# An attention-pooling recommender on one core: weigh and add_up one pass later, next-group work spread over DVE's list, exp still ahead of the copy of the second chunk's keys

## The chip, the core and the metric

The kernel runs on one core of one Trainium2 chip. The metric is the device time of one execution in microseconds (us). A core has a matmul engine (PE), with weight loads shown apart as PEld, and four more engines that work at the same time: DVE for element-wise and reducing instructions, ACT for activations and copies, POOL, which here only starts the gathers of table rows, and SP, which starts the other transfers. Each engine runs its own list in order, and the lists wait for each other by counting semaphores.

## The reference

For each of 2048 users there are a target tag, and a history of up to 200 tags and artists, of which a length per user is valid. All tables have rows of E = 64 floats.

```
q    = tag_table[target_tag]
keys = tag_table[hist_tags] + artist_table[hist_artists]        # 200 x 64 a user
att_in = concat([q, keys, q - keys, q * keys])
h = prelu(att_in @ att_w0.T + att_b0, att_a0)                   # 80 wide
h = prelu(h @ att_w1.T + att_b1, att_a1)                        # 40 wide
score = where(t < seq_length, h @ att_w2.T + att_b2, -1e9)
hist_att = softmax(score) @ keys
feat = concat([user_emb, q, target_artist_emb, hist_att])
out = sigmoid(two prelu layers (128, 64) and one output of feat)
```

## The kernel before, in words

A first part (some 130 us) sorts the users by the number of history entries that need work and writes a combined table, bank, to memory. Then 16 groups of 128 users are processed, one user to a partition. A group is walked in passes of 8 slots, a slot being one history entry of each user; the number of passes of a group depends on its longest user. There are 120 passes, in which a pass is made of two chunks of 4 slots, k = 0 and k = 1, with buffers of their own. The chunks follow each other through the engines:

- POOL gathers the rows of bank for a chunk into got[k], 4 gathers a chunk (`L561`), 8 for each pass but a group's first, whose rows lie in a tile of their own, first_got. It can start the gathers for a chunk of the next pass as soon as DVE has summed this pass's chunk out of got[k] (the fill, below), so it is at most one pass ahead. The addresses are in stage, which SP fills from slot_rows.
- ACT's lift (`L648`, `L649`) copies half of the landed rows into keys, and waits for the landing. DVE's fill (`L1182`, two instructions) sums them pairwise, and DVE's product (`L1188`) multiplies the 4 keys with the query. Below, "fill" is the pair of `L1182` and "product" is `L1188`.
- PE transposes the chunk's keys and products (turn, `L802`, 4 instructions); ACT copies them out of PSUM (turn, `L638`, "the copy of the transposed keys"); PE runs layer 0 (`L808`) on top of a base that ACT has put there (`L624`); ACT makes its negative part (relu0, `L661`) and DVE the prelu (prelu0, `L1200` with 81x512); PE runs layer 1 (`L815`), ACT relu1 (`L665`), DVE prelu1 (`L1200` with 128x256), PE layer 2 (`L825`), which gives the chunk's scores.
- ACT's hold (`L633`) copies the chunk's keys into held, where the weighted sum reads them. held has two halves, for even and odd passes, and each half has one more slot for the sum so far.
- When both chunks of a pass are through, DVE masks the scores and takes the extreme with the one so far (scores, `L1216`, `L1219`); ACT's exp (`L669`) makes prob, and `L671` carries the extreme on. In the list of ACT the exp of a pass stands between hold and turn of chunk 1, in front of the copy of that chunk's transposed keys.
- DVE multiplies prob's column 0 with slot_times (`L1225`), all 8 slots and the sum so far with prob (weigh, `L1230`, part = held * prob), and reduces part to the new sum so far (add_up, `L1237`).

DVE also prepares the next group. setup_ids and setup_slots (`L1102` to `L1153`) turn the ids of the next group's users into codes; extract (`L1164` to `L1173`) takes the eight largest codes of each user (a search for the eight largest, a conversion, a match_replace that deletes them, a mask) and writes them as addresses into slot_rows, one pass of the next group at a time. Group 0 extracts its own later passes too, so it has two extractions in each pass. At the end of a group, finish (`L1243`, `L1247`) divides the sum; the last layers of a group (mlp_..., mhid, in_row, in_col, results) are run two groups later. look_ahead (`L347`, `L363`) reads the length of the next group and its slots from memory into registers.

The order on each engine is written out by hand, as one list for the first two passes of a group and a loop for the rest. DVE's list is what is changed; its loop before, from line 1365 on, is

```
fill_next(0, g, i)
prelu0(1, i - 1)
extract(g + 1, i - first, 1)
prelu1(1, i - 1)
fill_next(1, g, i)
prelu0(0, i)
scores(i - 1, g, r, i - 1 - first)
...
weigh(i - 1, g, i - 1 - first)
prelu1(0, i)
add_up(i - 1)
```

so chunk 1 of a pass is finished while chunk 0 of the next one is started.

Of the kernel before, what the change touches and what calls it, by code (L numbers as in the profile page):

```python
# [8 lines left out]
ALU = mybir.AluOpType  # L9
# [3 lines left out]
P = 128  # L13
# [16 lines left out]
def program(nc, hist, own, user_table, tag_table, artist_table, a_w0, a_b0, a_a0, a_w1, a_b1, a_a1,  # L30
# [29 lines left out]
    with ExitStack() as ctx:  # L60
# [106 lines left out]
        slot_times = sb("slot_times", [P, 2 * PASSES])  # L167
# [203 lines left out]
        def half(g, r, n, extra=0):  # L371
            col = (g % 2) * (REGION // 2) + r // 2 + n * (PASS // 2) + extra // 2
            return nc.s_assert_within(col, 0, REGION - PASS // 2,
                                      skip_runtime_bounds_check_because="a group has at most PASSES passes")

        def cell(g, n):
            col = (g % 2) * PASSES + n
            return nc.s_assert_within(col, 0, 2 * PASSES - 1,
# [214 lines left out]
        def _(act):  # L593
# [332 lines left out]
        def _(dve):  # L926
# [140 lines left out]
            for n, ahead in enumerate((s_masked, s_sum, s_carried, s_slots, s_slots_0, s_top, s_whole, s_cut, s_placed,  # L1067
# [29 lines left out]
            def setup_ids(g):  # L1097

                by_table = [x[:, :].rearrange("p (n t) -> p n t", n=2) for x in (group_row, some)]
# [5 lines left out]
                    .then_inc(s_minus, 1)  # L1105
                dve.wait_ge(s_within, g + 1)
# [3 lines left out]
                                         ALU.min, ALU.is_gt).then_inc(s_some, 1)  # L1110
                dve.wait_ge(s_minus, 2 * g + 1)
                dve.scalar_tensor_tensor(minus[:, :], group_row[:, 0:IDS], -float(N), minus[:, :], ALU.max, ALU.add) \
                    .then_inc(s_minus, 1)
                dve.wait_ge(s_some, g + 1)
                dve.tensor_tensor(coded[:, 0:T], some[:, T:IDS], stamp[:, :], ALU.mult).then_inc(s_joined, 1)
                dve.tensor_tensor(coded[:, T:IDS], some[:, 0:T], stamp[:, :], ALU.mult).then_inc(s_joined, 1)
                dve.scalar_tensor_tensor(both[:, :], some[:, 0:T], 1.0, some[:, T:IDS], ALU.mult, ALU.mult,
# [8 lines left out]
            def setup_slots(g, into, r):  # L1126
# [20 lines left out]
                dve.tensor_copy(slot_times[:, bass.ds(cell(g, 0), 1)], copies[:, :])  # L1147
# [8 lines left out]
            def extract(g, n, into):  # L1156
# [9 lines left out]
                dve.reg_add(made, made, 1)  # L1166
                dve.wait_ge(s_planned, 1)
# [6 lines left out]
                                  ALU.bitwise_and).then_inc((s_slots_0, s_slots)[into], 1)  # L1174

# [45 lines left out]
            def weigh(i, g, n):  # L1221
# [3 lines left out]
                dve.tensor_tensor(prob[:, 0:1], prob[:, 0:1], slot_times[:, bass.ds(cell(g, n), 1)], ALU.mult) \  # L1225
                    .then_inc(s_timed, 1)
# [221 lines left out]
```

## Time and profile before

| what | value |
| --- | --- |
| time before, median of 3 runs | 1552.6 us (1548.59 to 1557.15) |
| profiled execution, its own time | 1550.34 us |
| its span | 1548.5 us |
| PE busy | 1124.1 us, 73% of the span |
| DVE busy | 1091.9 us, 71% |
| POOL busy | 918.4 us, 59% |
| ACT busy | 770.3 us, 50% |
| mean granted clock of PE | 0.607 |

The busy times are sums over stages that differ: the preparation up to about 130 us, group 0, the middle of the other groups, and the changes of group. The span is what the hardware profiler saw between the first and the last instruction; the execution's own time is 1.84 us longer. A granted clock of 0.5 is the lower of PE's two levels, 1.2 GHz; 1.0 is the higher, 2.4 GHz.

### The profile page before, as it was taken

What the parts mean: (1) busy time and instruction counts of PE and PEld (TensorE: products, weight loads), DVE (VectorE), ACT (ScalarE), POOL (GpSimd) and SP (SyncE); (2) the same over time, 40 slices, a digit from 0 to 9 for tenths busy, and PEclk for the clock granted to TensorE, in tenths of its full rate; (3) what the DMA queues carried; (4) which work ended last, traced back from release to release, by engine and by line L of the source; (5) the groups of instructions that cost most, each with busy time, mean ns of one, the idle gap of its engine ahead of it and who ended that gap; (6) DMA issues with size and microseconds to landing.
All of it is one profiled execution on the core that took longest, in us unless ns stands there. A gap on an engine that the chain in (4) does not pass through costs nothing. (4 is left out here: it accounts for less than half of the span.)

```text
span 1548.5 us, 22824 instructions
## 1 busy us (share of the span) xinstructions
PE 1124.1 (73%) x3593; PEld 569.1 (37%) x3594; DVE 1091.9 (71%) x3135; ACT 770.3 (50%) x2086; POOL 918.4 (59%) x967
## 2 busy tenths in 40 slices
PE   0014888869969878868877969879686969677655
PEld 0002343334434434434444434434343434334332
DVE  3816778677777777768767777677777777767765
ACT  2402555545545555554555545545454545455442
POOL 7733776657757746756766647657474647455510
PEclk9999555555565565565555565555556565666675
DMA  7881111411211111111111101112021102011110
GB/s 274 220 308 20 26 25 24 32 18 27 29 25 25 28 24 22 25 29 22 26 30 22 33 15 26 30 19 34 15 35 18 31 15 36 15 28 30 27 16 3
DMA packets 83747, 66.16 MB, mean 43 GB/s; under 512 B 60118, under 2 KB 66902, under 8 KB 82966
## 3 DMA queue, kind: packets, MB, share of 16 engines
q0 software_dynamic: 31232, 35.52, 13.0%
q1 hardware_dynamic: 51730, 24.05, 6.1%
q10 hardware_dynamic: 772, 6.47, 1.0%
q14 instruction: 11, 0.09, 0.0%
q8 instruction: 2, 0.03, 0.0%
HBM read 53.82 MB, written 18.04 MB: 46 GB/s over the span
## 5 line engine op out<-in xcount | busy, mean ns | idle before, releaser
L561 POOL DMA_INDIRECT got<-bank,stage x832 | 796.3, 957 | 518.4 <-issue 248.1
L808 PE MATMUL p<-keys_t,w_keys 128*81 128x512 f32 x480 | 454.8, 1049 | 44.8 <-ACT keys_t L638 44.5
L802 PE MATMUL p_t<-ident,keys 128*128 128x128 f32 x960 | 250.4, 412 | 157.7 <-DVE keys L1188 157.7
L825 PEld LDWEIGHTS p_s<-w,hid 128*128 128x128 f32 x960 | 224.5, 299 | 285.0 <-issue 285.0
L815 PE MATMUL p_1s<-hid,w 81*64 81x256 f32 x960 | 255.3, 622 | 6.3 <-DVE hid L1200 6.3
L661 ACT ACTIVATE neg<-p 81x512 f32<-81x512 f32 x240 | 141.6, 590 | 218.4 <-PE p L808 217.8
L802 PEld LDWEIGHTS p_t<-ident,keys 128*128 128x128 f32 x960 | 179.3, 223 | 170.1 <-DVE keys L1188 169.9
L1200 DVE SCALAR_TENSOR_TENSOR hid<-neg,coslopes,p 81x512 f32<-81x512 f32 x240 | 177.4, 739 | 59.1 <-ACT neg L661 58.6
L825 PE MATMUL p_s<-w,hid 128*128 128x2 f32 x960 | 194.2, 307 | 26.1 <-DVE hid L1200 25.0
L638 ACT ACTIVATE keys_t<-p_t 128x512 f32<-128x512 f32 x240 | 141.0, 588 | 90.1 <-PE p_t L802 90.1
L1200 DVE SCALAR_TENSOR_TENSOR hid<-neg,coslopes,p_1s 128x256 f32<-128x256 f32 x240 | 114.3, 476 | 95.0 <-ACT neg L665 95.0
L808 PEld LDWEIGHTS p<-keys_t,w_keys 128*81 128x81 f32 x480 | 80.3, 226 | 216.9 <-issue 216.9
L633 ACT ACTIVATE held<-keys 128x256 f32 x240 | 98.9, 412 | 116.5 <-DVE keys L1188 110.8
L1182 DVE SCALAR_TENSOR_TENSOR keys<-got,pair 128x64 f32<-128x64 f32 x416 | 98.6, 278 | 70.0 <-ACT keys L649 69.5
L1237 DVE TENSOR_REDUCE held<-part 128x585 f32 x120 | 142.1, 1184 | 0.0
L624 ACT ACTIVATE p<-c_q 81x512 f32 (+1 forms) x240 | 141.2, 588 | 0.0
L1188 DVE TENSOR_TENSOR keys<-keys,query 128x256 f32<-128x256 f32 x240 | 102.3, 426 | 32.9 <-DVE keys L1182 2.8
L665 ACT ACTIVATE neg<-p_1s 128x256 f32<-128x256 f32 x240 | 91.6, 382 | 60.3 <-PE p_1s L815 60.2
L1230 DVE TENSOR_TENSOR part<-held,prob 128x585 f32<-128x585 f32 x120 | 92.5, 771 | 37.5 <-DVE prob L1225 37.5
L648 ACT ACTIVATE pair<-slot_pair 128x2 f32 x240 | 48.1, 200 | 127.2 <-issue 78.0
L815 PEld LDWEIGHTS p_1s<-hid,w 81*64 81x64 f32 x960 | 70.4, 195 | 79.1 <-issue 44.8
L1164 DVE MAX8 top<-codes 128x8 f32<-128x400 f32 x137 | 77.9, 568 | 1.1 <-issue 0.4
(169 smaller groups left out, 850.7 us busy)
## 6 DMA issues: line engine op xcount, KB each, us to landing
got<-bank,stage POOLq DMA_INDIRECT x832, 2.4
bank<-main SPq DMA_DIRECT2D x2, 3104.0 KB
group_row<-sorted_rows SPq DMA_DIRECT2D x17, 204.0 KB
stage<-slot_rows SPq DMA_DIRECT2D x208, 2.0 KB
row_sb<-hist SPq DMA_DIRECT2D x4, 800.0 KB, 27.7
bank<-tag_table SPq DMA_DIRECT2D x1, 3125.0 KB
bank<-artist_table SPq DMA_DIRECT2D x1, 3125.0 KB
main<-tag_table ACTq DMA_DIRECT2D x1, 3104.0 KB
```

Of the source, the lines that this page charges most:

```text
L561: pool.indirect_dma_start(out=tile[k][:, t, :], out_offset=None, in_=bank, in_offset=bass.IndirectOffsetOnAxis(ap=by[k][:, t:t + 1].bitcas ...
L624: act.activation(p_0[k][0:X0, :].rearrange("x (t b) -> x t b", b=P), c_q[:, bass.ds(g % 2, 1), :].broadcast_to([X0, CHUNK, P]), ACT.Copy)
L633: act.activation(held[:, bass.ds((i % 2) * (PASS + 1) + k * CHUNK, CHUNK), 0:E], keys[k][:, :, E:P], ACT.Copy) \
L638: act.activation(keys_t[k][:, :], p_t[k][:, :], ACT.Copy).then_inc(s_keys_t[k], 1)
L661: act.activation(neg_0[k][:, :], p_0[k][0:X0, :], ACT.Relu, scale=-1.0).then_inc(s_neg0[k], 1)
L802: mm = pe.transpose(p_t[k][:, t * P:(t + 1) * P], keys[k][:, t, :], ident[:, :])
L808: pe.matmul(p_0[k][0:X0, :], w_keys[:, :], keys_t[k][:, :], start=False, stop=True, skip_group_check=True).then_inc(s_l0[k], 1)
L815: mm = pe.matmul(p_1[k][s * HALF_P:(s + 1) * HALF_P, :], w_1[:, :], by_parity[:, s], start=True, stop=True)
L825: mm = pe.matmul(p_s[:, c:c + 2], hid_1[k][:, t * P // 2:(t + 2) * P // 2], w_2[:, :], start=True, stop=True)
L1188: dve.tensor_tensor(keys[k][:, :, 0:E], keys[k][:, :, E:P], asked.broadcast_to([P, CHUNK, E]), ALU.mult) \
L1200: dve.scalar_tensor_tensor(hid, neg, coslope, x, ALU.mult, ALU.add).then_inc(done, 1)
L1237: dve.tensor_reduce(so_far, part[:, :, :].rearrange("p t e -> p e t"), AX_X, ALU.add).then_inc(s_sum, 1)
```

## The change

Only DVE's list, one wait of ACT and some set-up change. The parts:

- weigh and add_up of a pass stand one pass later: behind the product of chunk 0 of the pass after the next one, with prelu0 of chunk 1 between them. The part buffer and the sum keep their places; ACT's hold now waits for weigh (s_part) where it waited for add_up (s_sum).
- The product with slot_times, which is 1 in all passes of a group but the first, is made only for the first pass (times).
- extract is split in two: extract_top (the search) stands in the loop behind the fill of chunk 1, extract_rows (the rest) behind the scores.
- setup_ids is split in five parts that stand at several places of the first two passes of a group: setup_signs (`L1102`, `L1104`), setup_some (`L1107`), setup_ids (`L1112`), setup_stamps (`L1115`, `L1116`) and setup_codes (`L1117` to `L1123`).
- look_ahead moves from ahead of prelu1 of the group before to behind it.
- ACT's list is as before, the exp ahead of the copy of chunk 1's transposed keys.

The diff, cut:

```diff
@@ hold, on ACT @@
                 if not isinstance(i, int):
-                    act.wait_ge(s_sum, i)
+                    act.wait_ge(s_part, i)
@@ setup @@
-            def setup_ids(g):
+            def setup_signs(g):
+            def setup_some(g):       # some
+            def setup_ids(g):        # minus
+            def setup_stamps(g):     # coded, twice
+            def setup_codes(g):
...
-            def extract(g, n, into):
+            def extract_top(g, into):
...
+            def extract_rows(g, n, into):
...
+            def times(i, g):
+                dve.wait_ge(s_planned, 1)
+                dve.wait_ge(s_prob, i + 1)
+                dve.tensor_tensor(prob[:, 0:1], prob[:, 0:1], slot_times[:, bass.ds(g % 2, 1)], ALU.mult) \
+                    .then_inc(s_timed, 1)
+
+            def weigh(i, g):
                 weighed = held[:, bass.ds((i % 2) * (PASS + 1), PASS + 1), :]
...
-                dve.wait_ge(s_timed, i + 1)
+                dve.wait_ge(s_timed, g + 1)
@@ group @@
                 fill_first(0, g, first)
                 if before:
+                    weigh(older_pass, g - 1)
                     prelu0(1, first - 1)
-                look_ahead(g)
+                    add_up(older_pass)
+                setup_signs(g + 1)
                 if before:
                     prelu1(1, first - 1)
+                look_ahead(g)
                 fill_first(1, g, first)
+                setup_some(g + 1)
                 prelu0(0, first)
...
                     scores(first - 1, g - 1, r_ago, n_ago)
+                setup_ids(g + 1)
...
-                if before:
-                    weigh(first - 1, g - 1, n_ago)
...
                 prelu1(0, first)
-                if before:
-                    add_up(first - 1)
 
                 fill_next(0, g, second)
...
+                if before:
+                    weigh(first - 1, g - 1)
                 prelu0(1, first)
                 if before:
+                    add_up(first - 1)
                     finish(g - 1, first)
...
-                setup_ids(g + 1)
+                setup_stamps(g + 1)
                 prelu1(1, first)
                 fill_next(1, g, second)
+                setup_codes(g + 1)
                 prelu0(0, second)
                 scores(first, g, r, 0)
...
-                weigh(first, g, 0)
                 prelu1(0, second)
+                times(first, g)
                 extract(g + 1, 0, 1)
-                add_up(first)
...
+                dve.reg_mov(past, first)
                 with dve.If(end > second + 1):
                     with dve.Fori(first + 2, end) as i:
+                        dve.reg_add(past, past, 1)
                         fill_next(0, g, i)
+                        weigh(i - 2, g)
                         prelu0(1, i - 1)
-                        extract(g + 1, i - first, 1)
+                        add_up(i - 2)
                         prelu1(1, i - 1)
                         fill_next(1, g, i)
+                        extract_top(g + 1, 1)
                         prelu0(0, i)
                         scores(i - 1, g, r, i - 1 - first)
+                        extract_rows(g + 1, i - first, 1)
                         if not before:
                             extract(0, i + SOON, 0)
-                        weigh(i - 1, g, i - 1 - first)
                         prelu1(0, i)
-                        add_up(i - 1)
```

Three places of DVE's list, as the two programs have it. The first is the start of the loop for the third and later passes of a group. Before, the fill and product are followed by prelu0 of chunk 1 (hid, 81x512) and the whole extraction:

```order
L1182 SCALAR_TENSOR_TENSOR keys<-got,pair 128x64 x2
L1188 TENSOR_TENSOR keys<-keys,query 128x4x64
L1200 SCALAR_TENSOR_TENSOR hid<-neg,coslopes,p 81x512
L1164 MAX top<-codes 128x8
L1165 ISA
L1169 CAST top_int<-top 128x8
L1170 MATCH_REPLACE codes<-top,codes 128x400
L1173 ISA
L1173 TENSOR_SCALAR slot_rows<-top_int 128x8
L1200 SCALAR_TENSOR_TENSOR hid<-neg,coslopes,p_1s 128x256
```

After it, at the same place (the product is now line 1207, prelu 1219, weigh 1253, add_up 1260):

```order
L1201 SCALAR_TENSOR_TENSOR keys<-got,pair 128x64 x2
L1207 TENSOR_TENSOR keys<-keys,query 128x4x64
L1250 REGISTER_ALU
L1253 ISA
L1253 TENSOR_TENSOR part<-held,prob 128x585
L1219 SCALAR_TENSOR_TENSOR hid<-neg,coslopes,p 81x512
L1259 REGISTER_ALU
L1260 ISA
L1260 TENSOR_REDUCE held<-part 128x65
L1219 SCALAR_TENSOR_TENSOR hid<-neg,coslopes,p_1s 128x256
```

weigh has moved ahead of prelu0, add_up between prelu0 and prelu1, and the extraction is gone from here. The second place is the first pass of a group, from prelu0 of the old group's chunk 1 on. Before, look_ahead (lines 347 and 363) comes ahead of prelu1 (p_1s):

```order
L1200 SCALAR_TENSOR_TENSOR hid<-neg,coslopes,p 81x512
L347 ISA
L347 TENSOR_LOAD first_pass
L347 ISA x2
L1285 ISA
L363 TENSOR_LOAD rest_even
L363 ISA x2
L1200 SCALAR_TENSOR_TENSOR hid<-neg,coslopes,p_1s 128x256
L1182 SCALAR_TENSOR_TENSOR keys<-first_got,pair 128x64 x2
L1188 TENSOR_TENSOR keys<-keys,query 128x4x64
```

Afterwards it comes behind prelu1 and ahead of the fill of chunk 1, and setup_some follows the product:

```order
L1219 SCALAR_TENSOR_TENSOR hid<-neg,coslopes,p_1s 128x256
L347 ISA
L347 TENSOR_LOAD first_pass
L347 ISA x2
L1308 ISA
L363 TENSOR_LOAD rest_even
L363 ISA x2
L1201 SCALAR_TENSOR_TENSOR keys<-first_got,pair 128x64 x2
L1207 TENSOR_TENSOR keys<-keys,query 128x4x64
L1105 SCALAR_TENSOR_TENSOR some<-within,group_row 128x400
L1219 SCALAR_TENSOR_TENSOR hid<-neg,coslopes,p 81x512
```

The two register loads have changed sides of prelu1, and one setup instruction stands between the product and prelu0. The third place is the second pass of a group, from in_col (the placing of an older group's results) to the copy of zeros into held. Before:

```order
L1272 TENSOR_SCALAR in_col<-col_ids,home_cur,result 128x16
L1200 SCALAR_TENSOR_TENSOR hid<-neg,coslopes,p 81x512
L1243 ISA
L1243 RECIPROCAL inv_sum<-held 128x1
L1247 TENSOR_SCALAR feat<-held,inv_sum 128x64
```

Afterwards:

```order
L1295 TENSOR_SCALAR in_col<-col_ids,home_cur,result 128x16
L1253 ISA
L1253 TENSOR_TENSOR part<-held,prob 128x585
L1219 SCALAR_TENSOR_TENSOR hid<-neg,coslopes,p 81x512
L1260 ISA
L1260 TENSOR_REDUCE held<-part 128x65
L1266 ISA
L1266 RECIPROCAL inv_sum<-held 128x1
L1270 TENSOR_SCALAR feat<-held,inv_sum 128x64
```

weigh and add_up of the old group's last pass now stand around prelu0, directly ahead of the reciprocal that reads their sum.

## Rows read from the trace of the kernel before

**Rows 1.** Windows of single passes: length, busy us (count) by engine, clock, DMA.

```profile
core 0: us, PE busy (x) PEld busy (x) DVE busy (x) ACT busy (x) POOL busy (x), PEclk, DMA share, GB/s
...
839.50:849.55 10.05, 9.36 (x30) 4.75 (x28) 7.43 (x21) 5.93 (x17) 7.58 (x9) 0.50 0.15 27
...
900.19:915.37 15.18, 8.88 (x35) 4.86 (x36) 11.12 (x38) 7.30 (x22) 4.20 (x5) 0.66 0.05 9
915.37:929.75 14.38, 9.42 (x31) 4.36 (x29) 12.04 (x39) 5.84 (x16) 7.59 (x9) 0.62 0.09 16
```

**Rows 2.** Timeline, two places: start, us, engine, line, operation, [idle before <-releaser].

```profile
840.51 0.94 POOL L561 DMA_INDIRECT got<-bank,stage  x1 [0.30 <-issue]
840.87 0.77 DVE L1230 TENSOR_TENSOR part<-held,prob 128x585 f32<-128x585 f32 x1 [0.32 <-DVE prob L1225]
...
620.15 0.20 ACT L648 ACTIVATE pair<-slot_pair 128x2 f32 x1 [1.03 <-DMA got<-bank,stage]
...
621.27 0.43 DVE L1188 TENSOR_TENSOR keys<-keys,query 128x256 f32<-128x256 f32 x1
621.33 1.18 POOL L561 DMA_INDIRECT got<-bank,stage  x1 [0.30 <-DVE keys L1182]
```

**Rows 3.** The gathers: tile got on POOL, whole run.

```profile
L561 POOL DMA_INDIRECT got<-bank,stage x832: 938/944/1534, 129.1 to 1509.7; - x167
```

**Rows 4.** Windows of L1216 (scores): group 0; group 3's middle; sum of groups 1 to 12.

```profile
164.01:284.13 120.12, 1.66 (x12) 0.53 0.18 25
591.66:677.00 85.34, 1.21 (x8) 0.56 0.17 29
...
sum 631.86, DVE 9.41; mean DVE 0.78
```

**Rows 5.** Windows of L1216: sum over the 15 changes of group.

```profile
sum 604.23, DVE 6.88; mean DVE 0.46
```

**Rows 6.** Timeline of one flat pass, the waits around the fill of chunk 0.

```profile
841.80 0.29 ACT L649 ACTIVATE keys<-got 128x128 f32<-128x128 f32 x1
841.95 1.18 DVE L1237 TENSOR_REDUCE held<-part 128x585 f32 x1
...
843.05 0.47 DVE L1182 SCALAR_TENSOR_TENSOR keys<-got,pair 128x64 f32<-128x64 f32 x2
...
844.13 1.12 PE L802 MATMUL p_t<-ident,keys 128*128 128x128 f32 x4 [0.47 <-DVE keys L1188]
...
848.89 0.74 DVE L1200 SCALAR_TENSOR_TENSOR hid<-neg,coslopes,p 81x512 f32<-81x512 f32 x1 [0.69 <-ACT neg L661]
```

**Rows 7.** Lines of DVE, whole run: busy us, mean ns, idle before <-releasers.

```profile
L1230 DVE TENSOR_TENSOR part<-held,prob 128x585 f32<-128x585 f32 x120 | 92.5, 771 | 37.5 <-DVE prob L1225 37.5
L1164 DVE MAX8 top<-codes 128x8 f32<-128x400 f32 x137 | 77.9, 568 | 1.1 <-issue 0.4
L1170 DVE MATCH_REPLACE8 codes<-top,codes 128x400 f32<-128x400 f32 x137 | 76.5, 559 | 0.0
...
L1225 DVE TENSOR_TENSOR prob<-prob,slot_times 128x1 f32<-128x1 f32 x120 | 19.3, 160 | 48.1 <-ACT prob L669 47.5 <-issue 0.6
```

**Rows 8.** Timeline of one change of group (first and second pass).

```profile
897.39 0.48 DVE L1200 SCALAR_TENSOR_TENSOR hid<-neg,coslopes,p_1s 128x256 f32<-128x256 f32 x1 [2.53 <-ACT neg L665]
...
906.66 0.20 ACT L648 ACTIVATE pair<-slot_pair 128x2 f32 x1 [2.63 <-issue]
...
910.26 0.36 DVE L1102 TENSOR_SCALAR within<-places,group_row 128x200 f32<-128x200 f32 x1
...
910.82 0.63 DVE L1107 SCALAR_TENSOR_TENSOR some<-within,group_row 128x400 f32<-128x400 f32 x1
...
911.86 0.35 DVE L1115 TENSOR_TENSOR coded<-some,stamp 128x200 f32<-128x200 f32 x1
...
923.24 0.48 DVE L1182 SCALAR_TENSOR_TENSOR keys<-got,pair 128x64 f32<-128x64 f32 x2
...
924.33 1.12 PE L802 MATMUL p_t<-ident,keys 128*128 128x128 f32 x4 [4.20 <-DVE keys L1188]
```

More of the change, by code:

```diff
@@ L166, in program @@
         slot_pair = sb("slot_pair", [P, REGION])
-        slot_times = sb("slot_times", [P, 2 * PASSES])
+        slot_times = sb("slot_times", [P, 2])
         uq = sb("uq", [P, P])
@@ L373, in half @@
             return nc.s_assert_within(col, 0, REGION - PASS // 2,
[L374 to L378, printed above, removed]
                                       skip_runtime_bounds_check_because="a group has at most PASSES passes")
@@ L1064, in _ @@
             dve.tensor_scalar(neg_mb_1[:, :], mb_1[:, :], -1.0, None, ALU.mult).then_inc(s_wprep, 1)
-            for n, ahead in enumerate((s_masked, s_sum, s_carried, s_slots, s_slots_0, s_top, s_whole, s_cut, s_placed,
+            for n, ahead in enumerate((s_masked, s_part, s_sum, s_carried, s_slots, s_slots_0, s_top, s_whole, s_cut, s_placed,
                                        *s_summed, *s_first_summed)):
@@ L1113, in setup_ids @@
                     .then_inc(s_minus, 1)
+            def setup_stamps(g):
+                dve.wait_ge(s_planned, 1)
                 dve.wait_ge(s_some, g + 1)
@@ L1146, in setup_slots @@
                 dve.wait_ge(s_planned, 1)
-                dve.tensor_copy(slot_times[:, bass.ds(cell(g, 0), 1)], copies[:, :])
+                dve.tensor_copy(slot_times[:, bass.ds(g % 2, 1)], copies[:, :])
                 dve.tensor_scalar(slot_open[:, bass.ds(column(g, r, 0), 1)], copies[:, :], 0.0,
@@ L1166, in extract @@
                 dve.reg_add(made, made, 1)
+            def extract_rows(g, n, into):
+                left = (codes_0, codes)[into]
                 dve.wait_ge(s_planned, 1)
@@ L1174, in extract @@
                                   ALU.bitwise_and).then_inc((s_slots_0, s_slots)[into], 1)
+            def extract(g, n, into):
+                extract_top(g, into)
+                extract_rows(g, n, into)
             def fill(k, tile, done, count, g, i):
@@ L1219, in scores @@
                 dve.tensor_reduce(least[:, :], score[:, :], AX_X, ALU.min).then_inc(s_least, 1)
-            def weigh(i, g, n):
+            def times(i, g):
+                dve.wait_ge(s_planned, 1)
+                dve.wait_ge(s_prob, i + 1)
+                dve.tensor_tensor(prob[:, 0:1], prob[:, 0:1], slot_times[:, bass.ds(g % 2, 1)], ALU.mult) \
+                    .then_inc(s_timed, 1)
+            def weigh(i, g):
                 weighed = held[:, bass.ds((i % 2) * (PASS + 1), PASS + 1), :]
@@ L1277, in mlp_place @@
                 dve.tensor_tensor(results[:, :], results[:, :], pm_home, ALU.add).then_inc(s_placed, 1)
-            from_, until, next_until, slots, next_slots, ago, ago_slots = (
+            from_, until, next_until, slots, next_slots, ago, ago_slots, past = (
                 dve.alloc_register(name)
-                for name in ("from_", "until", "next_until", "slots", "next_slots", "ago", "ago_slots"))
+                for name in ("from_", "until", "next_until", "slots", "next_slots", "ago", "ago_slots", "past"))
             def look_ahead(g):
@@ L1381, in _ @@
             dve.reg_mov(slots, first_slots(dve, 0))
+            setup_signs(0)
+            setup_some(0)
             setup_ids(0)
+            setup_stamps(0)
+            setup_codes(0)
             setup_slots(0, 0, dve.snap(slots, min_val=0, max_val=PASS - LEAD))
@@ L1390, in _ @@
             first, _, _ = bounds(dve, from_, until, slots)
-            n_ago, r_ago = last_pass()
+            n_ago, r_ago, older_pass = last_pass()
+            weigh(older_pass, GROUPS - 1)
             prelu0(1, first - 1)
+            add_up(older_pass)
             mlp_prelu0(GROUPS - 2)
@@ L1397, in _ @@
             mlp_home(GROUPS - 2)
-            weigh(first - 1, GROUPS - 1, n_ago)
+            weigh(first - 1, GROUPS - 1)
             mlp_result(GROUPS - 2)
```

15 lines of the change are left out of this document (7 added, 8 removed).

## The prediction

> **What bounds the kernel now.** I read the busy time of single passes first. A full pass in the middle of a group takes 10.05 us; in it PE is busy 9.36, DVE 7.43, ACT 5.93 and POOL 7.58 us [rows 1]. No engine looks full, but POOL's busy time leaves out the 0.30 us that it spends between two gathers [rows 2]: eight gathers of 0.944 us [rows 3] with eight such gaps make 9.96, say 10.0 us. So POOL's gathers alone want 10.0 us for a full pass, and the loop of the other engines needs just as long, by coincidence. At the change of groups it is otherwise: the two passes there take 15.18 and 14.38 us, with DVE busy 11.12 and 12.04 of them, and POOL only 4.20 and 7.59 [rows 1].
>
> Next I added up the passes by kind, from the starts of the instruction that makes the scores. Group 0's stretch has 12 such starts in its row, the last at the edge, so 11 intervals in 120.12 us, 10.92 each; with the last of the group 12. (Group 0 does a second extraction in each pass.) The 62 intervals in the middle of groups 1 to 12 take 631.86 us, 10.19 each: most are 10.05, but in group 3, where POOL fell behind once, 8 intervals took 85.34 us, 10.67 each [rows 4]. The 15 changes of group, with the passes around them, take 604.23 us [rows 5].
>
> Then the timeline of one flat pass, to see which wait ends last. DVE ends add_up at 843.13 and only then starts the fill at 843.05 (starts overlap ends by some 0.08), though ACT's copy for it was done at 842.09. PE has finished layer 2 at 843.66 and idles 0.47 us before the transposes at 844.13, which wait for that fill [rows 6]. That is DVE's order, not DVE's load.
>
> **The flat loop.** The change takes weigh (0.771) and add_up (1.18) from the end of the pass, and puts them behind the next fill and its product; the product with slot_times (0.160, with 48.1 us of idle time ahead of 120 of them and 37.5 behind) stays only once in a group [rows 7]. The fill can then start at 842.12, as soon as ACT's copy is done, 0.93 earlier. PE takes the transposes when layer 2 ends, not when the keys are ready: about 843.52 for 844.13 (PE's starts, too, overlap ends a little), so 0.6 of the 0.93 is left. The rest of the half pass has to keep up with that: weigh now stands between the product and prelu0 of chunk 1, but its 0.77 us lie beside 1.1 us of transposes, so layer 1 follows them without a gap. Hold of chunk 0 now waits for weigh, ends some 0.5 us before the transposes do, and costs nothing. add_up lies beside layer 1 and ACT's relu. The search for the eight largest moves behind the second fill, into DVE's wait for relu0, which was 0.69 us at 848.89 [rows 6]; the search is 0.57 [rows 7], so it just fits; if it did not, 0.1 us per pass would be lost. Its rest goes behind the scores, where DVE waited for the exp. ACT's order doesn't change: exp still comes ahead of the copy of chunk 1's keys, so the second half is as before. The compute loop would so need 10.05 - 0.6 = 9.45 us.
>
> It won't get it for long. POOL needs 10.0, and it may fetch only one pass ahead, so each group gets about two passes at 9.45 until the landings are late (a gather lands some us behind its issue). From there POOL is the bound, and then its own rate counts. Here the trace has a surprise: a gather that starts while DVE is inside a TENSOR_TENSOR with both inputs in SBUF doesn't run until that ends. At 620.15 ACT's lift waits for a landing; the product of that fill starts 1.12 us later, at 621.27, and the gather due at 621.33 takes 1.18 instead of 0.94. A gather that has begun isn't disturbed: the one at 840.51 takes 0.94 with weigh starting at 840.87 [rows 2]. When passes follow the landings, this phase repeats, since landing, lift, fill and product are at fixed distances and the gathers are 1.25 apart. One hold of 0.24 in a pass gives 10.24, one in each half 10.48; weigh directly behind the product falls between two gathers. The bounds are 10.0 (no hold) and group 3's 10.67, which has weigh in a worse place and two late passes; I take 10.3, nearest to one hold.
>
> The Trainium skill, page "SBUF — State Buffer", section "Who interferes with whom", has the rule for this: such an instruction of DVE shares a port with GpSimd, and whichever is issued first blocks the other for its whole length. The trace agrees for DVE first (1.18 us); for the gather first it does not, since weigh at 840.87 still took 0.77.
>
> So of the 62 intervals, two in each of groups 1 to 11 and one in group 12 (23) go at 9.45, and 39 at 10.3: 217.4 + 401.7 = 619.1, against 631.86: **-12.8**. If POOL's rate were 10.0: 607.4, -24.5; at 10.67: 633.5, +1.7.
>
> **Group 0.** DVE is the bound of its pass, with the second extraction between scores and prelu1. Leaving out weigh with its wait and add_up there (0.77 + 0.31 + 1.18) and taking in the rest of the first extraction (0.56 for the match_replace [rows 7] and three tiny ones, an estimate of 0.85) makes the fill earlier by about 1.4; weigh ahead of prelu0 takes 0.35 back; 10.92 - 1.05 = 9.9, so POOL's 10.3 counts: 12 x -0.6 = **-7.4** (bounds: -3.0 at 10.67, -11 at 10.0).
>
> **The change of groups.** Two steps pull apart. In the first pass, look_ahead now stands between prelu1 and the fill of chunk 1. It was hidden in the 2.53 us in which DVE waited ahead of 897.39; now it is open. It reads two registers; ACT reads four between its last copy and its lift at 906.66, which takes 2.63 us, so 1.3 for two [rows 8]. prelu1 itself comes 0.8 earlier (the fill before it no longer waits for add_up). That leaves the fill of chunk 1 some 0.5 late; setup_some (0.63 [rows 8]) then stands ahead of prelu0, where DVE's wait for ACT takes up part of it. The scores come about 0.6 later, and ACT, which keeps the exp ahead of its copy, hands that on to the copy, to layer 0, and so to the lift at 906.66: +0.6. DVE's idle time before the fill at 907.09 grows by what was taken out ahead of it; it isn't used.
>
> In the second pass DVE has no idle time left up to the fill at 923.24. Out go weigh (0.77 and about 0.25 of wait; the mean over all is 37.5 / 120 = 0.31 [rows 7]), add_up (1.18) and the four first steps of the setup (910.26 to 911.86 [rows 8], 1.6); in come the weigh and add_up of the pass before (1.95) and a wait between add_up and the reciprocal, an estimate of 0.2: 3.8 - 2.15 = 1.65 less. With the 0.6 that is 1.0 earlier at the fill of 923.24; PE waits 4.20 us for it at 924.33 [rows 8], but layer 1 behind that also waits for prelu0, which now has weigh ahead of it: some 0.45 goes back. Net -0.5 for each of 15: **-7.5**. Bounds: -1.0 each (-15) if layer 1 isn't held up, +0.9 each (+13.5) if the delay of the first pass comes through and PE's clock, granted in full for part of that pass (0.66 on the mean [rows 1]), isn't granted there.
>
> **Sum.** -12.8 - 7.4 - 7.5 = -27.7 on the profiled execution's 1550.3, which is 1522.6. Before's median is 2.3 above that execution, so the forecast is 1525.
>
> **The rivals.**
> - No hold, POOL at 10.0: -24.5 - 11 - 10 gives about 1507. For it: flat passes of before, as at 840.51, run without a hold. Against: those passes aren't bound by landings, and group 3's are.
> - The groups' changes lose 0.9 instead of winning 0.5: -20.2 + 13.5, about 1546. [...] Against: DVE's list up to 923.24 is plainly shorter.
> - Slower: POOL falls behind at once and every full pass runs at group 3's 10.67. 62 x 10.67 - 631.86 is +29.7, with -3 and -7.5 about 1572. For it: the loop does get faster than POOL, and that is all that group 3 needed. Against: part of the holds there are weigh's, at its old place. It decides from 10.5 on: 62 x (10.5 - 10.19) = 19 eats the other two terms.
> - The waits form again at other places and nothing moves, 1552: the new list has the same work but for 104 tiny products. Against: PE's 0.47 us is seen to end with the fill.
> - A gather first holds DVE. The flat pass would keep weigh waiting up to 0.94 us ahead of prelu0, 9.45 becomes 10.4, only the changes of group win: about 1550. Against: the mean of 120 weighs is 0.771, as long as the one at 840.87. That rule is the second half of the skill's section.
>
> **How the numbers follow.** Forecast as worked out 0.45 (by itself 1514 to 1538), no hold 0.17, changes that lose 0.15, slower by holds 0.11, nothing moves 0.07, gather first 0.03, unforeseen 0.02. The range leaves out the slow case and what is below the bounds' sum: 1503 to 1557. A measurement of this kernel can tell some 0.5% (7.8 us) from no change: runs of before differ by that much. Faster by more than that: 0.45 + 0.17 + a fifth of the third case and half of the unforeseen, 0.66. Same: the rest of the third, nothing moves, gather first, less a share that falls on either side, 0.19. Slower 0.15.
>
> **What the profile after would show.** Flat passes: the transposes begin at the end of layer 2, no idle time for DVE keys; ACT's lift waits for the DMA of got instead; POOL's waits for DVE keys shrink, gathers over 1.0 us become more frequent, at the products. Interval 9.4 to 9.6 for about two passes of a group, then 10.2 to 10.5. Group 0 at 10.3. Change of group: the fill of chunk 1 in the first pass about 0.5 later against prelu1, three passes together shorter by 0.5. I am wrong if intervals stay at 10.05 with PE still waiting for keys (nothing moved), if they stand at 10.6 from a group's third pass on (holds), or if the 15 changes take more than 604 us.

## The result, and the profile after

The changed kernel takes 1545.49 us in the median of 20 runs (1538.33 to 1550.6), the one before 1554.95 (1546.64 to 1559.29, 20 runs). The ratio is 0.9946, with a 95% interval of 0.9932 to 0.9960: by the ratio 8.4 us faster. The forecast was 1525, some 28 us faster. The direction was right and the size was off by a factor of three.

The page of the changed kernel begins so; its span is 5.7 us shorter:

```profile
span 1542.8 us, 22689 instructions
...
PE 1142.9 (74%) x3593; PEld 584.2 (38%) x3594; DVE 1093.1 (71%) x3032; ACT 763.5 (49%) x2086; POOL 922.8 (60%) x967
```

The windows between the starts of scores (now `L1235`) answer to [rows 4] and [rows 5]. The rows are group 0's 11 intervals; the sum over the middle of groups 1 to 12; over the 15 changes of group; then, of these changes, the intervals up to a group's first scores, and those from there to its second (group 14 has only two passes, so one interval is in both); last, the interval ahead of a group's last one, groups 1 to 12:

```profile
169.02:282.28 113.26, 1.65 (x11) 1.00 0.19 26
...
sum 628.55, DVE 9.28; mean DVE 0.77
...
sum 603.35, DVE 6.66; mean DVE 0.44
...
sum 415.35, DVE 4.54; mean DVE 0.30
...
sum 203.46, DVE 2.26; mean DVE 0.15
...
sum 135.29, DVE 1.79; mean DVE 0.15
```

The same last three sums in the kernel before:

```profile
sum 401.72, DVE 4.70; mean DVE 0.31
...
sum 218.52, DVE 2.33; mean DVE 0.16
...
sum 125.59, DVE 1.83; mean DVE 0.15
```

And the landings of the gathers in the kernel before, from the view of tile got in [rows 3]:

```profile
DMA to landing us min/median/max: 2.3/2.4/6.5
```

So group 0 won 120.12 - 113.26 = 6.9 us (7.4 were forecast for 12 intervals), the middle of the groups 3.3 (12.8), the changes of group 0.9 (7.5). The second passes won 15.1 and the way to a group's first scores lost 13.6. The remaining difference between these 11 us and the span's 5.7 lies mostly ahead of group 0: the first gather started 4.9 us later than in [rows 3] (134.0 for 129.1). That part varies from execution to execution, by as much in kernels that don't differ there: in the experiments below it starts at 128.7 in a4_oldplace, which prepares as the changed kernel does, and at 135.1 in b1_loads, which prepares as the one before.

The single passes of group 5 show where the middle's gain went (length, busy us and counts of PE, PEld, DVE, ACT, POOL, clock, DMA share, GB/s):

```profile
823.45:832.96 9.51, 9.27 (x30) 4.72 (x28) 7.38 (x21) 5.94 (x17) 7.35 (x8) 0.50 0.16 28
832.96:842.52 9.56, 9.32 (x30) 4.72 (x28) 7.56 (x21) 6.09 (x17) 7.15 (x8) 0.50 0.14 24
842.52:852.50 9.98, 9.45 (x30) 4.78 (x28) 7.54 (x20) 5.97 (x17) 7.54 (x9) 0.50 0.16 27
...
872.71:883.85 11.14, 9.50 (x29) 4.80 (x28) 7.54 (x20) 5.83 (x16) 5.45 (x6) 0.50 0.26 46
```

Two passes at 9.5, then POOL's pace, and at the end a pass of 11.14, where the kernel before has 9.81 in this group. Of these intervals ahead of a group's last one, 11 of 12 are over 11 us in the changed kernel, and 3 (11.20, 11.48 and 12.30) in the one before. Group 0 has such an interval too, just behind the 11 that were summed: 14.93 us, and 14.17 before. The timeline at these places:

```profile
836.98 1.09 PE L797 MATMUL p_t<-ident,keys 128*128 128x128 f32 x4
...
854.92 0.20 ACT L643 ACTIVATE pair<-slot_pair 128x2 f32 x1 [0.74 <-DMA got<-bank,stage]
...
877.44 0.94 POOL L556 DMA_INDIRECT got<-bank,stage  x1 [0.30 <-issue]
881.26 0.20 ACT L643 ACTIVATE pair<-slot_pair 128x2 f32 x1 [1.62 <-DMA got<-bank,stage]
882.85 1.12 PE L797 MATMUL p_t<-ident,keys 128*128 128x128 f32 x4 [1.07 <-DVE keys L1207]
...
893.01 0.48 DVE L1201 SCALAR_TENSOR_TENSOR keys<-first_got,pair 128x64 f32<-128x64 f32 x2 [1.19 <-issue]
```

At 836.98 the transposes follow layer 2 with no idle time, where [rows 6] has 0.47: the wait is gone. At 854.92 ACT waits for the landing: POOL is the bound. At 881.26 it waits 1.62 for the last chunk of the group, whose last gather was issued at 877.44 and landed at 881.06; that is 3.6 us, where the median landing is 2.4. At 893.01 look_ahead is in the open, with 1.19 us of "issue" ahead of the fill of chunk 1.

### The profile page after: what moved, and what is told of

Its sections match the earlier page's. It is cut to its first block, busy times and chain, and to the rows that moved or that the text cites. A ratio compares the mean times of both kernels' runs of the same rounds, so it can differ in the third digit from the quotient of the medians.

```text
span 1542.8 us, 22689 instructions
## 1 busy us (share of the span) xinstructions
PE 1142.9 (74%) x3593; PEld 584.2 (38%) x3594; DVE 1093.1 (71%) x3032; ACT 763.5 (49%) x2086; POOL 922.8 (60%) x967
## 4 chain that ended last, share of the span: by engine, by line
DMA 26%; issue 17%; DVE 16%; POOL 10%; PE 9%; ACT 4%; SPq 4%; DVEq 4%; ACTq 3%; POOLq 0%
DMA got<-bank,stage 17%; POOL got L556 10%; DMA stage<-slot_rows 8%; PE p L803 4%; DVE hid L1219 3%; DVE keys L1201 2%; DVE top L1175 2%; PE p_1s L810 1%; SPq L438 1%; DVE held L1260 1%; PE p_t L797 1%; ACTq L359 1%; DMA first_stage<-slot_rows 1%; DVE part L1253 1%; PE p_s L820 1%
## 5 line engine op out<-in xcount | busy, mean ns | idle before, releaser
L803 PE MATMUL p<-keys_t,w_keys 128*81 128x512 f32 x480 | 460.7, 1062 | 42.2 <-ACT keys_t L633 42.1
L797 PE MATMUL p_t<-ident,keys 128*128 128x128 f32 x960 | 255.0, 418 | 114.3 <-DVE keys L1207 107.1
L820 PEld LDWEIGHTS p_s<-w,hid 128*128 128x128 f32 x960 | 235.0, 311 | 257.9 <-issue 257.8
L810 PE MATMUL p_1s<-hid,w 81*64 81x256 f32 x960 | 259.5, 631 | 36.4 <-DVE hid L1219 35.4
L820 PE MATMUL p_s<-w,hid 128*128 128x2 f32 x960 | 199.0, 312 | 7.8 <-DVE hid L1219 7.7
```

Source lines behind the costliest of these rows:

```text
L797: mm = pe.transpose(p_t[k][:, t * P:(t + 1) * P], keys[k][:, t, :], ident[:, :])
L803: pe.matmul(p_0[k][0:X0, :], w_keys[:, :], keys_t[k][:, :], start=False, stop=True, skip_group_check=True).then_inc(s_l0[k], 1)
L810: mm = pe.matmul(p_1[k][s * HALF_P:(s + 1) * HALF_P, :], w_1[:, :], by_parity[:, s], start=True, stop=True)
L820: mm = pe.matmul(p_s[:, c:c + 2], hid_1[k][:, t * P // 2:(t + 2) * P // 2], w_2[:, :], start=True, stop=True)
```

## The experiments

All ratios are to the kernel before, from runs on the same chip.

**a1_loads, b1_loads: the loads of the next group's heads and ids later.** On SP, in the changed kernel and in the one before, the second pass's load of addresses goes ahead of them:

```diff
+                load_pass(1)
                 sp.wait_ge(s_planned, 1)
                 sp.wait_ge(s_uq_turned, groups)
...
                 load_heads(g + 1)
...
                 load_group_row(g + 1)
-                with sp.Fori(first + 1, end) as i:
...
+                with sp.If(end > first + 2):
+                    with sp.Fori(first + 2, end) as i:
+                        load_pass(i - first)
```

> The changed kernel, with one edit on SP: the loads of the next group's heads (uq, query) and of its group_row are issued behind the stage loads of a group's second pass, not ahead of them. In the changed kernel the last gathered chunk of group 5 landed at 881.06, 3.6 us after the issue of its last gather (877.44), where the one before took 2.4, and ACT's lift waited 1.62 us for it; the three loads were issued at 877.74, 878.36 and 878.95. Theory A (the loop is bound by POOL's gathers, and what the first passes of a group win is given back at its end because these loads delay the last landing): the interval ahead of a group's last falls from 11.1 to 11.8 to about 10.1, about -1.2 us in each of some 13 groups, -12 to -16 us, so a ratio to the kernel before of about 0.985. Rival (the last chunk is late by POOL's own order, or the end of the group is bound elsewhere): the intervals stay, ratio 0.9946 as for the changed kernel.

> The kernel before, with the same edit on SP's loads. In the kernel before the lift of that chunk waited only 0.02 us at 887.00, since the loop of the other engines was itself at that pace. Theory A (these loads cost only where the loop is ahead of POOL): -0 to -4 us, ratio 0.997 to 1.0. Rival (the loads delay any group's end): as much as in the changed kernel, -12 to -16 us, ratio about 0.991.

Measured: 0.9949 (0.9930 to 0.9968) and 1.0007 (0.9986 to 1.0028). The middle of the groups went from 628.55 to 626.70 in the changed kernel. These loads do not make the last chunk late: theory A's second half falls. What the landings of all chunks then showed is told in the expectation of a6_spread.

**a2_look: look_ahead moved into DVE's idle time.**

```diff
                 if before:
                     prelu1(1, first - 1)
-                look_ahead(g)
                 fill_first(1, g, first)
...
                 prelu1(0, first)
+                look_ahead(g)
```

> The changed kernel, with one edit on DVE: look_ahead stands behind prelu1 of chunk 0 in a group's first pass, ahead of the fill that waits 4 to 5 us for ACT, not ahead of the fill of chunk 1. Theory B (look_ahead's 1.19 us ahead of that fill at 893.01 goes through to the end of the pass, which was costed at +0.6 a group): the 15 first passes get 0.6 to 1.2 us shorter each, -9 to -18 us, ratio 0.983 to 0.989; the passes in which PE's clock was the lower one (16.5 us and more) may become as short as the others. Rival (the first pass is bound by another chain, PE's query work and ACT's own look_ahead): less than -3 us, ratio 0.993 to 0.995.

Measured: 0.9849 (0.9816 to 0.9883), 15 us less than the changed kernel. The windows up to the first scores are back at what they were before the change (401.72), and in the view by lines the idle time ahead of the first fills, 17.9 us of "issue" in the changed kernel, is gone:

```profile
sum 401.50, DVE 4.68; mean DVE 0.31
```

```profile
L1201 DVE SCALAR_TENSOR_TENSOR keys<-first_got,pair 128x64 f32<-128x64 f32 x64 | 15.3, 279 | 11.0 <-ACT keys L644 10.1 <-issue 0.8
```

So look_ahead's place cost 13.9 us, 0.92 for each change of group on the mean. It isn't the same in all: in five groups, which take 28.05 to 28.31 up to their first scores in the changed kernel, the edit takes off 1.7 us each; in nine, at 26.87 to 27.45, 0.5 each.

**a5_both: both edits.**

> The changed kernel with both edits, SP's loads and DVE's look_ahead. By theories A and B together -21 to -34 us against the changed kernel, ratio 0.973 to 0.981. If the two hide each other (POOL's chain sets the start of the next group's passes either way), the ratio is that of the better of the two alone.

Measured: 0.9854 (0.9820 to 0.9888), as a2_look alone, which fits a1_loads.

**a6_spread, b6_spread: empty slots read different rows.** A slot without an entry has code 0, so that all 128 partitions fetched row 0:

```diff
-                dve.tensor_copy(top_int[:, :], top[:, :]).then_inc(s_whole, 1)
+                dve.tensor_scalar(top_int[:, :], top[:, :], pad_row[:, 0:1], None, ALU.max).then_inc(s_whole, 1)
```

pad_row is 97 times the partition. In these two kernels an entry of a single row with a number below pad_row reads pad_row in place of its own, so that their sums are not the reference's; a8_look_spread and later kernels avoid it by an offset in the codes.

> The changed kernel, in which a slot that has no history entry left reads a row of bank of its partition's own (row 97 times the partition) and not row 0, the same for all; such slots weigh nothing in the sum. The trace showed the last chunk of every group landing 3.3 to 4.2 us after its last gather's issue, also where no other load was near (the last of group 13 at 1466.14: 3.73; the median of all is 2.45), and in group 0, whose users differ most, the last five chunks at 2.87, 3.26, 4.28, 5.87 and 6.43. Theory C (late because most of the 128 reads of such a gather hit one row): these landings fall to about 2.4, the interval ahead of a group's last from 11.1-11.8 to 10.0-10.6, some -1.2 us in each of 13 groups and -3 in group 0, -15 to -19 us in all, ratio 0.983 to 0.986. Rival (late because of what follows on the queue or the end of the burst): nothing, 0.9946.

> The kernel before, with the same edit of the rows that empty slots read. Theory C: the landings fall as well, but its loop was not waiting for them (the lift at 887.00 waited 0.02), so only the last pass of some groups and group 0 get shorter: 0 to -5 us, ratio 0.997 to 1.0. If the kernel before gains as much as the changed one (-15 us, 0.990), then its ends of groups were bound by the same landings, and the change had not brought the wait out.

Measured: 0.9789 (0.9760 to 0.9818) for the changed kernel, by the ratios 24 us less than without the edit, and 0.9989 (0.9972 to 1.0006) for the one before. The windows of the changed kernel with the edit (group 0, the middle, the changes, the interval ahead of the last), and the landings in its view of tile got:

```profile
167.84:280.27 112.43, 1.65 (x11) 0.50 0.14 26
...
sum 614.12, DVE 9.26; mean DVE 0.77
...
sum 603.88, DVE 6.64; mean DVE 0.44
...
sum 119.63, DVE 1.76; mean DVE 0.15
```

```profile
DMA to landing us min/median/max: 2.3/2.5/3.9
```

The longest landing falls from 6.5 in the kernel before to 3.9. In the changed kernel's own trace 19 of the 208 chunks land more than 3 us after their last gather's issue, the latest 6.4; with the edit 3 do. The 12 intervals ahead of a group's last go from 135.29 to 119.63, 11.3 to 10.0 each, and the middle's 628.55 becomes 614.12; the changes of group stay. The interval of group 0 that was 14.93 becomes 10.64, another 4.3 us. In a8_look_spread, where each entry keeps its own row, the 12 intervals are as short (120.25). In the kernel before the same edit is worth nothing that can be told in the time. Its trace shows that the late landings cost it a little too: group 0's interval falls from 14.17 to 10.89 and the 12 intervals from 125.59 to 122.17, but the second passes take 221.77 instead of 218.52; why they do was not looked for. Most of its loop was late enough for the late landings. Theory C stands.

**a3_three, b3_three: three gathers a chunk.**

```diff
-        LANDED = 16 * CHUNK
+        LANDED = 16 * (CHUNK - 1)
...
-                        for t in range(CHUNK):
+                        for t in range(CHUNK - 1):
                             gather(got, stage, k, t, s_got)
```

> The changed kernel with three gathers for a chunk and not four (the fourth slot of each chunk is left out: it stays zero, so the scores and sums are not the reference's; every other instruction runs as before). POOL then needs 7.5 us for a pass. This shows the pace of the other engines' loop alone, which was forecast at 9.45 us for a full pass in the middle of a group, and group 0's at 9.9. If the step of the forecast on the loop is right, all 62 passes go at 9.4 to 9.6 and the time falls by some 25 to 30 us against the changed kernel (ratio about 0.977). If something else than POOL held the later passes at 10.0, they stay there.

> The kernel before with three gathers for a chunk and not four (same part left out). If its loop is at 10.05 us by DVE's order and not by POOL, its flat passes stay at 10.05, and only group 3's stretch at 10.5 to 10.7 and some ends of groups go down: -5 to -8 us, ratio 0.995 to 0.997. If POOL was what held it, the passes go below 10.0.

Measured: 0.9561 (0.9529 to 0.9593) and 0.9949 (0.9931 to 0.9967). Passes of group 3 of the changed kernel with three gathers:

```profile
571.69:581.20 9.51, 9.27 (x30) 4.72 (x28) 7.38 (x20) 5.92 (x17) 6.10 (x6) 0.50 0.12 21
...
637.85:647.37 9.52, 9.28 (x30) 4.72 (x28) 7.39 (x21) 5.93 (x17) 4.98 (x6) 0.50 0.26 50
```

The same group of the kernel before with three gathers:

```profile
593.63:603.70 10.07, 9.36 (x30) 4.74 (x28) 7.43 (x21) 5.92 (x17) 5.66 (x6) 0.50 0.12 20
```

The loop alone does run at 9.5 up to the group's end, and the old one at 10.07. Group 0's 11 intervals take 109.22 us, 9.93 each, where the forecast had 9.9 for DVE's list. The gain is larger than expected: the middle falls by 45.3 us, to 583.26. Of these, 21 are in the 12 intervals ahead of a group's last, which go from 11.3 to 9.5: with POOL ahead, the late last landings are covered too.

**a4_oldplace: weigh and add_up at the end of their own pass again.**

```diff
                 if before:
-                    weigh(older_pass, g - 1)
                     prelu0(1, first - 1)
-                    add_up(older_pass)
...
                 extract(g + 1, 1, 1)
+                weigh(first, g)
+                add_up(first)
...
                         fill_next(0, g, i)
-                        weigh(i - 2, g)
                         prelu0(1, i - 1)
-                        add_up(i - 2)
...
+                        weigh(i - 1, g)
                         prelu1(0, i)
+                        add_up(i - 1)
```

> The changed kernel with the loop's part undone: weigh and add_up stand at the end of the same pass again (weigh ahead of prelu1 of chunk 0, add_up behind it, ahead of the next fill); the rest of the change stays, the single product with slot_times, the split search and the new first two passes among it. If the 0.6 us of a pass came from where weigh and add_up stand, the first full passes of a group go back from 9.5 to 9.9-10.05 us. If POOL and the late last landing are what bounds a group from its third full pass on, that costs little in the end: 0 to +6 us against the changed kernel, ratio 0.994 to 0.999. If the place is worth its 0.6 in every pass, +35 us, ratio about 1.017.

Measured: 1.0214 (1.0182 to 1.0247), slower than both kernels; I had expected next to nothing. A flat pass, group 0's 11 intervals, the middle and the second passes:

```profile
841.38:851.27 9.89, 9.36 (x30) 4.78 (x28) 7.21 (x20) 5.89 (x17) 7.45 (x9) 0.50 0.15 27
...
164.01:290.01 126.00, 1.67 (x12) 0.53 0.16 23
...
sum 633.78, DVE 9.39; mean DVE 0.78
...
sum 226.90, DVE 2.26; mean DVE 0.15
```

The flat passes behaved as expected: 9.89, some 0.4 of the 0.55 us are the place of weigh and add_up, the rest what else the change moved, and the middle loses only 5 us. But group 0 loses 12.7 us, and the second passes 23.4: there DVE has next to no idle time between the scores and the next fill, where the pair now stands. (This kernel is not the one before again: its group 0 takes 126.00 for 120.12, since the rest of the first search also stands behind the scores. The second pass holds two such pairs in this kernel, that of the old group's last pass and its own, so 23.4 is more than the move alone.) The sizes are thus upper bounds; that the pair's place counts most in the passes that DVE bounds is what they show.

**a8_look_spread, a9_best: what the runs point to.** a8 has look_ahead late and the rows spread; a9 moves ACT's look_ahead as well:

```diff
-                look_ahead(g)
-                with act.Fori(first + 1, end) as i:
...
+                one(first + 1, True)
+                look_landed(g)
+                with act.If(end > first + 2):
+                    with act.Fori(first + 2, end) as i:
+                        one(i)
```

where one(i) is the old body of the loop, with two of the register loads behind relu0 in its first turn, and look_landed the other two.

> The changed kernel with look_ahead behind prelu1 of chunk 0 and with the empty slots' rows spread over bank; here each entry keeps its own row and only empty slots are spread, with no instruction more in the loop. The two gains were measured apart at 0.9849 and 0.9789 against 0.9946. If they lie at different places (the first pass of a group; the last landing of a group) they add up: 0.9946 - 0.0097 - 0.0157, about 0.969, some 1505 us. If the earlier first pass only runs into POOL's chain, 0.976 to 0.979.

> The same, and ACT's look_ahead, whose four register loads stood ahead of the second pass's lift and showed as 2.62 us of idle time at 902.63, moved behind relu0 of that pass (two loads) and behind the pass (two). By the same reading as for DVE's: most of 2.6 us for each of 15 groups, -25 to -39 us more, ratio 0.944 to 0.953. Rival: the second pass is bound by DVE's list up to the fill of the third (3.3 us of PE's wait at 919.43), so an earlier lift wins less than 1 us a group, ratio 0.960 to 0.969.

Measured: 0.9730 (0.9700 to 0.9759), 1512.16 us, a little less than the sum of the two; and 0.9480 (0.9451 to 0.9509), 1474.57 us, faster than both kernels. In a9 the way to the first scores, and the second passes:

```profile
sum 364.32, DVE 4.69; mean DVE 0.31
...
sum 203.34, DVE 2.28; mean DVE 0.15
```

364.32 against 405.27 in a8 is 2.7 us for each of 15 groups: all of ACT's register loads lay on the path.

**b10_act_spread: the kernel before with the edits that don't depend on the change.**

> The kernel before, with the two edits that do not depend on the change: ACT's look_ahead moved into the second pass, and the empty slots' rows spread over bank (each entry keeps its own row). DVE's list stays that of before, look_ahead included. This says what the change is worth once the waits that hid it are gone: the last kernel, the changed one with the same edits and DVE's look_ahead moved, stands at 0.948. If DVE's new order is worth what the forecast summed, and more with the spread rows (-28 us and up), this kernel stands at 0.966 to 0.980. If those two edits alone make the gain, it stands at 0.948 to 0.953.

Measured: 0.9723 (0.9696 to 0.9750). Between it and a9_best DVE's order (with look_ahead in idle time) is worth 0.948 / 0.9723 = 0.975, some 38 us. The windows of b10 (group 0, the middle, the changes of group as a whole, the second passes) and, for a9, the first three:

```profile
162.27:283.17 120.90, 1.65 (x12) 0.54 0.14 25
...
sum 627.96, DVE 9.33; mean DVE 0.78
...
sum 566.82, DVE 6.97; mean DVE 0.46
...
sum 219.27, DVE 2.42; mean DVE 0.16
```

```profile
168.45:280.64 112.19, 1.63 (x12) 1.00 0.15 26
...
sum 614.69, DVE 9.31; mean DVE 0.78
...
sum 552.71, DVE 6.82; mean DVE 0.45
```

Group 0 -8.7, the middle -13.3, the changes of group -14.1, of which the second passes make -15.9; the first passes come out even (364.32 and 363.76), since DVE's look_ahead is out of their way. So the forecast's terms (-7.4, -12.8, -7.5) are there or exceeded once the two waits that hid them are gone. That the middle is so near is partly luck: -12.8 came from a rate of 10.3, and most passes now run at about 10.0.

## Why the prediction was right about the mechanism and wrong about the size

**The wait removed** (right). PE's 0.47 us ended with the fill, as the forecast read it, and the loop's own pace is 9.5 us (forecast 9.45), shown free of POOL by a3_three. Group 0's term was right as well (6.9 measured over 11 intervals, 10.30 each), in part by luck: nine of the 11 took 10.1 to 10.3, the last one 11.5. The clock bears on these passes as well: in b1_loads, with the old order of DVE, they took 10.24, at a granted clock of 0.67 where [rows 4] has 0.53. In the changed kernel the matmuls of group 0 ran at the lower level (last section), so its gain doesn't come from there.

**"From there POOL is the bound, and then its own rate counts"** (the step that failed first). The rate itself was better than I took: 10.0 in most passes, not 10.3 (two passes of 11.75, in groups 3 and 6, bring the mean to 10.15). The holds behind DVE's product that I expected once in each pass stayed rare, 68 of 832 gathers took over 1.0 us (44 before), and the mean gather is 963 ns for 957 before. But the 62 intervals were then summed as if every landing came as late as any other. The last chunks of a group land 3.3 to 4.2 us after their issue (in group 0 up to 6.4), since the slots of users who have no entries left all read one row; the old loop reached them just when they had landed, the new one stands waiting. 12 intervals at 11.3 and not 10.0 is 15.7 us, and a6_spread gave 14.4 of them back in the middle. Against the kernel before (125.59) they lost 9.7 us, which is the missing -9.5 of this term.

**"+0.6" for the first pass** (too small on the mean). look_ahead behind prelu1 cost 0.92 a group, 13.9 us, by a2_look. I had let an earlier prelu1 pay for half of it. Against the kernel before, nine of the groups take 0.66 us more up to their first scores, as forecast, and five take 1.57 more. In these five the first scores came 16.5 to 16.7 us behind the last ones of the group ahead, in most others 15.5. The same 10 us of one of the five and of one of the others (the third column from the end is the granted clock), and in each the feature matmuls that begin with uq and those that make c_q (start, us):

```profile
890.00:900.00 10.00, 8.71 (x35) 5.05 (x33) 5.71 (x17) 5.70 (x19) 1.92 (x2) 0.67 0.06 10
993.50:1003.50 10.00, 7.12 (x35) 3.72 (x33) 5.73 (x17) 5.59 (x19) 1.91 (x2) 0.84 0.06 10
```

```profile
892.61 0.64 PE L855 MATMUL p_m<-uq_t,mw 128*128 x2
898.78 0.70 PE L842 MATMUL p_q<-uq_t,w_q 128*81 x2
...
996.12 0.39 PE L855 MATMUL p_m<-uq_t,mw 128*128 x2
1001.50 0.44 PE L842 MATMUL p_q<-uq_t,w_q 128*81 x2
```

In the first, the granted clock is 1.0 only from 893.7 to 897.1 and 0.5 around it, so that both pairs fall outside; in the second it is 1.0 from 996.1 to 1002.9, and both fall inside. The forecast had the clock as a bound of this term. In both PE had just had much the same idle times (1.07 us ahead of 882.85, 1.16 ahead of 986.37). With look_ahead moved, none of the five is that long in a2_look. Why its place shortened the stretch at the full clock, and what decides in which groups, was not tried and stays open.

**The second pass** (right): -15.1 in 15 passes, -1.0 each. The net of the change of groups, -0.5 each, became -0.06, since the first pass, at +0.91, took nearly all of it.

**The rivals.** "No hold" gave the right rate for POOL and the wrong time (1507). "The groups' changes lose 0.9" came out at 1546, close to the measured time, but with the wrong terms: the changes were neutral, and the loss lay in the middle, which won 3.3 where this rival had 12.8. "Nothing moves", "slower by holds" and "gather first" did not come.

## What to carry to other kernels

A shorter loop is worth its time only up to the next thing that it will wait for, so read the transfers' tail and not their median: the 2.4 us of the median hid landings of 3.3 to 6.4 us, at the one place where the loop now arrives earlier. Indices of padding that all point at one row make such a tail; spreading them cost nothing that could be told here (0.9989 in the kernel that gained nothing by it). Where an instruction moves out of a hidden wait, price it in full at its new place: look_ahead cost 0.92 of its 1.19 us, and the same kind of loads on ACT, which the change left where they were, 2.7 us a group.

## What the runs showed of the hardware

A gather whose 128 reads mostly hit one row lands late: up to 6.5 us after its issue. With the rows spread, at the same number of reads and bytes, the longest landing is 2.9 in a9_best, 3.9 in a6_spread, and 3.0 in the kernel before with spread rows:

```profile
DMA to landing us min/median/max: 2.3/2.4/3.0
```

A cast of 8 columns from f32 to int32 on DVE can wait for a gather that has begun. In the changed kernel:

```profile
842.25 0.94 POOL L556 DMA_INDIRECT got<-bank,stage  x1 [0.30 <-issue]
842.78 0.41 DVE L1184 CAST top_int<-top 128x8 int32<-128x8 f32 x1
...
862.47 0.94 POOL L556 DMA_INDIRECT got<-bank,stage  x1 [0.30 <-issue]
862.66 0.17 DVE L1184 CAST top_int<-top 128x8 int32<-128x8 f32 x1
```

The first cast starts 0.53 us into a gather and ends with it, at 843.19; the second starts 0.19 into one and takes its usual 0.17. The Trainium skill, page "SBUF — State Buffer", section "Who interferes with whom", says that a cast may take the port pair that DVE shares with GpSimd, and that whoever issues first then keeps it for the whole instruction. The trace agrees that a cast can be made to wait by a gather begun earlier, but here only in the gather's last 0.4 us or so: over the whole trace, casts that began up to 0.49 us into a gather took 0.17 to 0.20 us, and those that began 0.52 to 0.69 into one ended with it. It cost nothing here: prelu1, behind it on DVE, still waited 0.53 us for ACT.

A gather that starts while DVE is inside the product is held: in [rows 2] the product ends at 621.70, and the gather that started at 621.33 ends at 622.51, 0.81 us later. In the trace of the kernel before, the gathers that started 0.05 to 0.30 us into a product or a weigh all ended 0.81 to 0.83 us behind it. The mean product is 0.43 us long and a gather by itself 0.94, so by estimate they had done some 0.1 us when DVE's instruction held them.

The granted clock that a window shows may not be the one in force: group 0's row of the changed kernel has 1.00, since this trace holds no record of the clock before 354.4 us. Its matmuls take as long as at 0.50 in another row of this trace, and nearly twice as long as where the records grant 1.0 (the last line):

```profile
221.22 1.97 PE L803 MATMUL p<-keys_t,w_keys 128*81 128x512 f32 x2 [0.27 <-ACT keys_t L633]
...
913.45 1.97 PE L803 MATMUL p<-keys_t,w_keys 128*81 128x512 f32 x2 [0.30 <-ACT keys_t L633]
...
1000.45 1.06 PE L803 MATMUL p<-keys_t,w_keys 128*81 128x512 f32 x2 [0.55 <-ACT keys_t L633]
```
